# One joint score burst per chunk, keys spread by DMA, one fused gather: a change to a one-layer language-model tower

## The chip, the cores and the metric

The kernel runs on one core of one Trainium2 chip. The metric is the device time of one execution, in microseconds (us). The kernel before was timed in three runs.

## The reference

8192 tokens (64 positions x 128 sequences), 256 features, all in fp32. For each token `id`:

```python
base = emb_table[id]; dom = domain_map[id]                 # -1 for 80% of the ids
h = base + 0.1 * sum_d (dom == d) * (base @ W_exp[d].T) @ W_proj[d].T   # 8 domains, 32 wide
xn = layernorm(h)
q, k, v = xn @ Wq.T + bq, xn @ Wk.T + bk, xn @ Wv.T + bv   # 16 heads of 16
q = q / (4 * exp(beta[head]))
scores = q k^T + bias       # causal, distance a multiple of 4 and under 512
h = h + softmax(scores) v @ Wo.T + bo
xn = layernorm(h); logits = xn @ Wg + bg                   # 8 gates
h = h + (xn @ We + be) * max(softmax(logits))
```

With 64 positions and a dilation of 4, a token sees only the 16 positions of its own residue class in its own sequence. The host therefore orders the tokens so that 16 consecutive rows are one such class. Attention is then block-diagonal in blocks of 16.

## The kernel before, in words

**Tiling.** The tokens are cut into 32 chunks of 256 (two tiles t of 128). A tile has four blocks b of 32 tokens, so a block holds two classes and the mask of 32x32 is the same for all. Heads are numbered 4u + i: quad u, slot i. All weights lie in SBUF for the whole run. Full-size products take three passes (high x high, high x low, low x high) over operands that are split into a rounded high part, made by ACT (`save_hi`), and a rest, made by DVE (`save_lo`). They come in two forms: `features_out` (line 740) and `tokens_out` (line 751), 12 matmuls of 128x256 each. Transposes are at line 729.

**Staging.** `run_steps` calls each engine's `step` once for every n. In a step each stage works on the chunk n − lag. So each engine runs a hand-written order of stages of up to six different chunks, and semaphores with counts hold the engines together. PE's order (line 908 on) by stage and lag: k (2), expert-to-token projection (1), three transposes (4, 5, 0), v (2), domains (0), q (2), output (4), expert (0), scores of tile 0 (2), transpose (1), feed-forward (5), context (3), scores of tile 1 (2). PSUM has eight banks, shared between stages: the scores of tile 0 use the bank of k, those of tile 1 the bank of the base transpose and of the attention output.

**Scores.** `save_k` (ACT, line 417) writes k_t, the keys with features on partitions. `spread_k` (DVE, line 606) makes k_slots from it by four multiplications with a 0/1 column (slot_mask): slot i keeps the features of head slot i and has zeros elsewhere. `score_product` (line 837) then computes, for each block and quad, 32 queries against 4 slots x 32 keys over 64 feature rows:

```python
for b in range(BLOCKS):
    for u in range(4):
        rows = slice(64 * (u % 2), 64 * (u % 2) + 64)
        pe.matmul(ps_scores[t][32 * u:32 * u + 32, 4 * b:4 * b + 4, :],
                  q_t[c.par][rows, u // 2, cols], k_slots[c.par][rows, u // 2, :, cols])
```

The row half of the array is u % 2 and the column group is u, which makes four places. Each tile is one burst with its own semaphore. DVE masks the scores (line 613) and takes maxima (619), POOL subtracts them (336), ACT takes exponentials (449), and DVE transposes in 32x32 blocks (626).

**Context.** ACT writes v_diag from PSUM with 16 activations a chunk (line 441): the values lie block-diagonal over the quads, with a 17th column of ones that yields the sum of the probabilities, and slot i as the innermost index, so the product reads it with a stride of four. DVE clears v_diag of each parity once at the start (544) and sets the ones (547). `context_product` (856) is 32 matmuls of 128 rows x 32 columns, 68 moving columns each. `divide_context` (632, 634) divides.

**Gather.** SP loads the 256 ids of a chunk. POOL issues four indirect DMAs a chunk, two of 128 embedding rows (281) and two of 128 domains (285). It casts the domains (292), and PE spreads them over the partitions (775). `mask_experts` (DVE, 577) keeps the features of the token's own domain. SP also stores the output (266), 256 KB a chunk.

## Time and profile before

| | us |
|---|---|
| median of 3 runs (lowest, highest) | 574.35 (574.07, 574.60) |
| the profiled execution's own time | 572.66 |
| its span, first to last instruction | 570.9 |
| mean granted TensorE clock, as a share of full speed | 0.982 |

The span is the part of the profiled execution that the trace shows; its own time has 1.8 us around it. Busy times of engines overlap, so they don't add up to the span. In the rows, PE is the matmul side of TensorE and PEld its weight loads; both record two instructions for each fp32 matmul of the code (x2048 for 1024), and one for each fp32r matmul and each transpose. A matmul's recorded duration holds its way through the array, and matmuls overlap, so what one costs is read from start to start. "x32" is a run of 32 instructions. L837 is line 837 of the kernel before.

### The profile page before, as it was taken

The page shows a single profiled execution, that of the slowest core. Times are in us where ns is not written, and L with a number is a line of the kernel's source. Part 1 is how long each engine was busy: PE and PEld are TensorE (multiplying, and loading weights), DVE is VectorE, ACT ScalarE, POOL GpSimd, SP SyncE. Part 2 cuts the span into 40 slices and gives each one's busy share as a digit, 9 for nine tenths or more (in the row PEclk, how much of TensorE's full clock was granted, in tenths as well). Part 3 has the DMA queues.
Part 4 walks back from the last instruction along what each step waited for, and adds up shares of the span by engine and source line. Part 5 has one row for each costly group of instructions (what it writes and reads, how often), then busy time and mean ns, then how long its engine had stood idle before and what let it go on. Part 6 is the DMA issues. An engine that isn't in the chain of part 4 may idle for free.

```text
span 570.9 us, 19639 instructions
## 1 busy us (share of the span) xinstructions
PE 535.8 (94%) x7370; PEld 500.3 (88%) x7370; DVE 462.4 (81%) x1120; ACT 401.4 (70%) x1066; POOL 376.1 (66%) x552
## 2 busy tenths in 40 slices
PE   2569999999999999999999999999999999999973
PEld 2468999999999999999999999999999999999862
DVE  3757888888898888888988888889888888898873
ACT  3237787778777777787777777877777778777831
POOL 4456876777766767777667777766677777644420
PEclk9889999999999999999999999999999999999996
DMA  5010100101111111011111110111101101100011
GB/s 164 18 29 6 35 21 21 40 21 39 40 38 40 29 31 40 21 40 38 40 39 27 34 39 21 41 39 39 39 26 35 40 20 40 40 20 21 21 38 37
DMA packets 20995, 20.04 MB, mean 35 GB/s; under 512 B 8740, under 2 KB 18854, under 8 KB 20902
## 3 DMA queue, kind: packets, MB, share of 16 engines
q1 hardware_dynamic: 15782, 10.36, 5.9%
q0 software_dynamic: 5120, 8.43, 5.4%
q8 instruction: 60, 0.98, 0.7%
q14 instruction: 33, 0.27, 0.2%
HBM read 10.39 MB, written 8.39 MB: 33 GB/s over the span
## 4 chain that ended last, share of the span: by engine, by line
PE 89%; DVE 4%; issue 2%; POOL 2%; ACT 2%; DMA 1%; DVEq 0%; POOLq 0%
PE ps L751 31%; PE ps L740 24%; PE ps L856 12%; PE ps L837 11%; PE ps L729 10%; ACT v_diag L441 1%; POOL base L281 1%; PE ps L775 1%; DMA dom_int<-domain_map,id_sb 1%; DVE ln_raw L564 0%; POOL dom_int L285 0%; DVE v_diag L544 0%; DMA id_sb<-ids 0%; DVE wv_lo L539 0%; POOL ln_rstd L304 0%
## 5 line engine op out<-in xcount | busy, mean ns | idle before, releaser
L441 ACT ACTIVATE v_diag<-ps 32x128 f32<-32x128 f32 x512 | 136.8, 267 | 5.6
L336 POOL TENSOR_TENSOR shifted<-scores,score_max 128x512 f32<-128x512 f32 x64 | 67.2, 1049 | 38.8 <-DVE score_max L619 38.8
L281 POOL DMA_INDIRECT base<-emb_table,id_sb x64 | 68.9, 1076 | 26.8 <-issue 24.2
L388 ACT ACTIVATE xn<-h,ln_shift,ln_rstd 128x256 f32<-128x256 f32 x128 | 69.7, 597 | 8.0 <-POOL ln_shift L311 4.8
L285 POOL DMA_INDIRECT dom_int<-domain_map,id_sb x64 | 60.7, 949 | 19.5 <-issue 19.5
L856 PE MATMUL ps<-v_diag,probs_t 128*32 128x68 f32 x2048 | 70.0, 303 | 0.0
L837 PE MATMUL ps<-k_slots,q_t 64*32 64x128 f32 x2048 | 69.7, 274 | 0.0
L856 PEld LDWEIGHTS ps<-v_diag,probs_t 128*32 128x32 f32 x2048 | 60.6, 126 | 4.6 <-issue 0.3
L837 PEld LDWEIGHTS ps<-k_slots,q_t 64*32 64x32 f32 x2048 | 52.4, 107 | 11.6 <-issue 7.3
L301 POOL TENSOR_TENSOR ln_var<-ln_stat,eps 128x2 f32<-128x2 f32 x64 | 13.3, 208 | 74.0 <-DVE ln_stat L568 74.0
L395 ACT ACTIVATE base_hi<-ps 128x512 fp32r<-128x512 f32 x32 | 19.1, 598 | 57.4 <-PE ps L729 57.4
L400 ACT ACTIVATE expert_hi<-expert_t 128x512 fp32r<-128x512 f32 x32 | 20.2, 631 | 49.3 <-DVE expert_t L577 49.3
L652 DVE TENSOR_REDUCE gate_sum<-gate_exp 128x2 f32<-128x16 f32 x32 | 5.4, 170 | 59.6 <-ACT gate_exp L410 59.6
L606 DVE TENSOR_SCALAR k_slots<-k_t,const_sb 128x512 f32<-128x512 f32 x128 | 53.4, 479 | 0.0
L556 DVE TENSOR_TENSOR xn_lo<-ps,xn_hi 128x512 fp32r<-128x512 f32 x64 | 43.0, 672 | 7.5 <-ACT xn_hi L395 5.3
L304 POOL TENSOR_TENSOR ln_rstd<-ln_var,minus_half 128x2 f32<-128x2 f32 x64 | 45.6, 712 | 5.0
L564 DVE BATCH_NORM_STATS2 ln_raw<-h 128x6 f32<-128x256 f32 x128 | 47.9, 416 | 1.2
L320 POOL TENSOR_TENSOR expert_lo<-expert_t,expert_hi 128x512 fp32r<-128x512 f32 x32 | 41.9, 1309 | 6.0 <-ACT expert_hi L400 5.2
L619 DVE TENSOR_REDUCE score_max<-scores 128x16 f32<-128x512 f32 x64 | 43.5, 680 | 1.1
L626 DVE STREAM_TRANSPOSE probs_t<-probs 128x512 f32<-128x512 f32 x64 | 44.3, 694 | 0.0
L613 DVE TENSOR_TENSOR scores<-ps,const_sb 128x512 f32<-128x512 f32 x64 | 43.5, 679 | 1.0 <-PE ps L837 1.0
L740 PE MATMUL ps<-base_hi,w_exp_hi 128*128 128x256 f32 x128 | 37.4, 292 | 7.2 <-DVE base_lo L556 7.2
(122 smaller groups left out, 1889.1 us busy)
## 6 DMA issues: line engine op xcount, KB each, us to landing
out<-out_sb SPq DMA_DIRECT2D x32, 256.0 KB, 2.2
base<-emb_table,id_sb POOLq DMA_INDIRECT x64
dom_int<-domain_map,id_sb POOLq DMA_INDIRECT x64, 2.4
id_sb<-ids SPq DMA_DIRECT2D x32, 1.0 KB, 1.9
w_exp_sb<-w_exp SPq DMA_DIRECT2D x1, 256.0 KB, 2.9
w_proj_sb<-w_proj SPq DMA_DIRECT2D x1, 256.0 KB, 3.1
wq_sb<-wq SPq DMA_DIRECT2D x1, 256.0 KB, 2.9
wk_sb<-wk SPq DMA_DIRECT2D x1, 256.0 KB, 3.3
```

The costliest lines, as they stand in the source:

```text
L281: pool.indirect_dma_start(base[c.par][:, t, :], None, emb_table, bass.IndirectOffsetOnAxis(id_sb[c.par][:, t:t + 1], 0))\
L285: pool.indirect_dma_start(dom_int[c.par][:, t:t + 1], None, domain_map, bass.IndirectOffsetOnAxis(id_sb[c.par][:, t:t + 1], 0))\
L336: pool.tensor_tensor(shifted[t][:, :, :], scores[t][:, :, :], score_max[t][:, :].unsqueeze(2).to_broadcast([128, 16, BLOCK]), ALU.subtract ...
L388: last = act.activation(dst[p][:, t, :], src[:, t, :], ACT.Identity, scale=L["rstd"][p][:, t:t + 1], bias=L["shift"][p][:, t:t + 1])
L441: last = act.activation(v_diag[c.par][32 * u:32 * u + 32, :, b, u, 0:D_HEAD, :], ps_v[32 * b:32 * b + 32, :, 64 * u:64 * u + 64] .rearrang ...
L564: last = dve.bn_stats(L["raw"][p][:, t, :], src[:, t, :])
L606: last = dve.tensor_scalar(k_slots[c.par][:, :, i, :], k_t[c.par][:, :, :], slot_mask[:, i:i + 1], None, ALU.mult)
L729: last = pe.transpose(dst[:, a, t * TILE:(t + 1) * TILE], src[:, t, a * 128:(a + 1) * 128], ident)
L740: last = pe.matmul(dst[:, m, :], w[:, a, m * 128:(m + 1) * 128], src[:, a, :], start=(a == 0 and n == 0), stop=(a == HALVES - 1 and n == 2))
L751: last = pe.matmul(dst[:, t, :], src[:, a, t * TILE:(t + 1) * TILE], w[:, a, :], start=(a == 0 and n == 0), stop=(a == HALVES - 1 and n == 2))
L837: last = pe.matmul(ps_scores[t][32 * u:32 * u + 32, 4 * b:4 * b + 4, :], q_t[c.par][rows, u // 2, cols], k_slots[c.par][rows, u // 2, :, c ...
L856: last = pe.matmul(ps_ctx[32 * b:32 * b + 32, t, 4 * i:4 * i + 4, :], probs_t[c.par][t][:, 4 * b + i, :], v_diag[c.par][:, t, b, :, :, i], ...
```

## The change

- **Scores.** One burst a chunk covers both tiles. The two scores banks are now filled by block parity j = b % 2 instead of by tile. The column group is `group_of(u, b)` = u, with its last bit flipped for odd blocks. Scores wait for the spread keys and for both banks.
- **Keys.** k_t and k_slots hold features in slot-minor order (the host permutes the columns of Wq, Wk and their biases), so slot i is every fourth partition. SP moves those rows with four SBUF to SBUF DMAs a chunk. POOL clears k_slots of both parities once.
- **Context.** v_diag is laid out by block, quad, tile, slot, 17 columns, and read without a stride. POOL clears it, DVE sets the ones in 32 small writes. ACT writes it in two halves with two other stages between them.
- **Gather.** Ids come in one load. The table's rows are 257 words, 256 of embedding and one of the domain, so two gathers a chunk remain, issued at lag −1. The cast reads the row's last column.
- **Order.** PE: expert product before output product; scores after feed-forward, before context. DVE: both masks and both maxima first, of lag 3, then the division, then the last stage (now lag 6). POOL's lags are renumbered by one (its stages stood one step ahead of the other engines' before as well), both score shifts come first there and the bias addition moves from three chunks later to its own chunk's first residual. The steps run from n = −1 to 37 instead of 0 to 36.

The diff, cut to its core:

```diff
-IDS_LAG, LAST_LAG = -2, 5
+LAST_LAG = 6
 
 
 def run_steps(step):
 
-    for n in range(N_CHUNK + LAST_LAG):
+    for n in range(-1, N_CHUNK + LAST_LAG):
         step(lambda lag: Chunk(n - lag) if 0 <= n - lag < N_CHUNK else None)
+
+
+def group_of(quad, block):
+
+    return quad ^ (block % 2)
...
-        k_slots = pair("k_slots", [128, HALVES, 4, CHUNK])
-
-
-        v_diag = pair("v_diag", [128, 2, BLOCKS, 4, D_HEAD + 1, 4])
+        k_slots = pair("k_slots", [128, 4, HALVES, CHUNK])
+
+
+        v_diag = pair("v_diag", [128, BLOCKS, 4, 2, 4, PER_HEAD])
...
+            def spread_k(c):
+                if c.k < 2:
+                    sp.wait_ge(s_cleared, 2 * c.k + 1)
+                sp.wait_ge(k_saved, c.k + 1)
+                wait_past(sp, scores_done, c.k - 1)
+                for i in range(4):
+                    sp.dma_start(k_slots[c.par][i:128:4, i, :, :], k_t[c.par][i:128:4, :, :])\
+                      .then_inc(k_spread[c.par], 16)
+
             def step(chunk_of):
-                if (c := chunk_of(IDS_LAG)) is not None:
-                    load_ids(c)
+                if (c := chunk_of(2)) is not None:
+                    spread_k(c)
...
             def gather(c):
-                pool.wait_ge(ids_in[c.par], 16 * c.pair + 16)
-
+                if is_first(c):
+                    pool.wait_ge(ids_in, 16)
                 wait_past(pool, h1_saved, c.k - 1)
                 wait_past(pool, dom_cast, c.k - 1)
                 for t in range(2):
-                    pool.indirect_dma_start(base[c.par][:, t, :], None, emb_table,
-                                            bass.IndirectOffsetOnAxis(id_sb[c.par][:, t:t + 1], 0))\
+                    at = 2 * c.k + t
+                    pool.indirect_dma_start(base[c.par][:, t, :].bitcast(INT32), None, rows,
+                                            bass.IndirectOffsetOnAxis(id_sb[:, at:at + 1], 0))\
                         .then_inc(base_in[c.par], 16)
-                for t in range(2):
-                    pool.indirect_dma_start(dom_int[c.par][:, t:t + 1], None, domain_map,
-                                            bass.IndirectOffsetOnAxis(id_sb[c.par][:, t:t + 1], 0))\
-                        .then_inc(dom_in[c.par], 16)
 
             def cast_domains(c):
-                pool.wait_ge(dom_in[c.par], 32 * c.pair + 32)
+                pool.wait_ge(base_in[c.par], 32 * c.pair + 32)
                 wait_past(pool, dom_spread, c.k - 1)
-                pool.tensor_copy(dom_bf[c.par][:, :], dom_int[c.par][:, :]).then_inc(dom_cast, 1)
+                pool.tensor_copy(dom_bf[c.par][:, :], base[c.par][:, :, DIM].bitcast(INT32)).then_inc(dom_cast, 1)
+
+            def clear_spreads(p):
+
+                pool.memset(k_slots[p][:, :, :, :], 0.0).then_inc(s_cleared, 1)
+                pool.memset(v_diag[p][:, :, :, :, :, :], 0.0).then_inc(s_cleared, 1)
...
             def step(chunk_of):
+                if (c := chunk_of(3)) is not None:
+                    shift_scores(c, 0)
+                    shift_scores(c, 1)
+                if (c := chunk_of(0)) is not None:
+                    cast_domains(c)
+                if (c := chunk_of(1)) is not None:
+                    layernorm_scalars(0, c)
+                if (c := chunk_of(1)) is not None:
+                    add_output_bias(c)
+                if (c := chunk_of(-1)) is not None:
+                    gather(c)
+                    if is_first(c):
+                        clear_spreads(0)
+                        clear_spreads(1)
+                if (c := chunk_of(0)) is not None:
+                    save_expert_lo(c)
                 if (c := chunk_of(4)) is not None:
-                    shift_scores(c, 0)
-                if (c := chunk_of(1)) is not None:
-                    cast_domains(c)
-                if (c := chunk_of(4)) is not None:
-                    add_output_bias(c)
-                    shift_scores(c, 1)
-                if (c := chunk_of(2)) is not None:
-                    layernorm_scalars(0, c)
-                if (c := chunk_of(0)) is not None:
-                    gather(c)
-                if (c := chunk_of(1)) is not None:
-                    save_expert_lo(c)
-                if (c := chunk_of(5)) is not None:
                     layernorm_scalars(1, c)
...
-            def save_v_diagonal(c):
+            def save_v_diagonal(c, blocks):
 
                 act.wait_ge(v_done, c.k + 1)
                 wait_past(act, ctx_done, c.k - 1)
                 if c.k < 2:
-                    act.wait_ge(v_diag_cleared, 2 * c.k + 2)
-                for b in range(BLOCKS):
+                    act.wait_ge(v_ones, c.k + 1)
+                for b in blocks:
                     for u in range(4):
-                        last = act.activation(v_diag[c.par][32 * u:32 * u + 32, :, b, u, 0:D_HEAD, :],
+                        g = group_of(u, b)
+                        last = act.activation(v_diag[c.par][32 * g:32 * g + 32, b, u, :, :, 0:D_HEAD],
                                               ps_v[32 * b:32 * b + 32, :, 64 * u:64 * u + 64]
-                                              .rearrange("p t (d i) -> p t d i", i=4), ACT.Copy)
+                                              .rearrange("p t (i d) -> p t i d", i=4), ACT.Copy)
                 last.then_inc(v_saved, 1)
...
+            def set_v_ones(p):
+
+                dve.wait_ge(s_cleared, 2 * p + 2)
+                for g in range(4):
+                    for b in range(BLOCKS):
+                        last = dve.memset(v_diag[p][32 * g:32 * g + 32, b, group_of(g, b), :, :, D_HEAD], 1.0)
+                last.then_inc(v_ones, 1)
...
-            def spread_k(c):
-                dve.wait_ge(k_saved, c.k + 1)
-                for t in range(2):
-                    wait_past(dve, scores_done[t], c.k - 1)
-                for i in range(4):
-                    last = dve.tensor_scalar(k_slots[c.par][:, :, i, :], k_t[c.par][:, :, :],
-                                             slot_mask[:, i:i + 1], None, ALU.mult)
-                last.then_inc(k_spread, 1)
...
             def step(chunk_of):
+                if (c := chunk_of(3)) is not None:
+                    mask_scores(c, 0)
+                    mask_scores(c, 1)
+                if (c := chunk_of(3)) is not None:
+                    take_max(c, 0)
+                    take_max(c, 1)
+                if (c := chunk_of(4)) is not None:
+                    divide_context(c)
+                if (c := chunk_of(6)) is not None:
+                    best_probability(c)
+                    final_residual(c)
+                if (c := chunk_of(1)) is not None:
+                    first_residual(c)
+                if (c := chunk_of(1)) is not None:
+                    statistics(0, c, h1[c.quad])
+                if (c := chunk_of(4)) is not None:
+                    save_lo(c, ps_ctx_t, ctx_hi, ctx_lo, ctx_hi_saved, ctx_lo_saved, attn_done)
                 if (c := chunk_of(0)) is not None:
                     save_lo(c, ps_base_t, base_hi, base_lo, base_hi_saved, base_lo_saved, expert_done)
-                if (c := chunk_of(4)) is not None:
-                    save_lo(c, ps_ctx_t, ctx_hi, ctx_lo, ctx_hi_saved, ctx_lo_saved, attn_done)
-                if (c := chunk_of(2)) is not None:
-                    spread_k(c)
-                if (c := chunk_of(3)) is not None:
-                    turn_probs(c, 0)
+                    if is_first(c):
+                        split_weights(("w_proj",), (w_proj_sb,), 1)
                 if (c := chunk_of(5)) is not None:
                     save_lo(c, ps_xn2_t, xn2_hi, xn2_lo, xn2_hi_saved, xn2_lo_saved, ffn_done)
                 if (c := chunk_of(3)) is not None:
+                    turn_probs(c, 0)
                     turn_probs(c, 1)
                 if (c := chunk_of(0)) is not None:
-                    if is_first(c):
-                        split_weights(("w_proj",), (w_proj_sb,), 1)
                     mask_experts(c)
                     if is_first(c):
                         split_weights(("wq", "wk", "wv"), (wq_sb, wk_sb, wv_sb), 2)
                         split_biases()
                 if (c := chunk_of(4)) is not None:
                     second_residual(c)
-                if (c := chunk_of(2)) is not None:
-                    mask_scores(c, 0)
-                if (c := chunk_of(1)) is not None:
-                    save_lo(c, ps_xn1_t, xn1_hi, xn1_lo, xn1_hi_saved, xn1_lo_saved, v_done)
                 if (c := chunk_of(4)) is not None:
                     statistics(1, c, h2[c.quad])
+                if (c := chunk_of(1)) is not None:
+                    save_lo(c, ps_xn1_t, xn1_hi, xn1_lo, xn1_hi_saved, xn1_lo_saved, v_done)
                 if (c := chunk_of(5)) is not None:
                     shift_gate(c)
-                if (c := chunk_of(2)) is not None:
-                    take_max(c, 0)
-                if (c := chunk_of(5)) is not None:
-                    best_probability(c)
-                if (c := chunk_of(3)) is not None:
-                    divide_context(c)
-                if (c := chunk_of(2)) is not None:
-                    mask_scores(c, 1)
-                    take_max(c, 1)
-                if (c := chunk_of(5)) is not None:
-                    final_residual(c)
-                if (c := chunk_of(0)) is not None:
-                    first_residual(c)
-                    statistics(0, c, h1[c.quad])
                 if (c := chunk_of(1)) is not None:
                     if is_first(c):
-                        clear_v_diagonal(1)
+                        set_v_ones(0)
+                        set_v_ones(1)
...
-            def score_product(c, t):
+            def score_product(c):
                 pe.wait_ge(q_saved, c.k + 1)
-                pe.wait_ge(k_spread, c.k + 1)
-                wait_past(pe, scores_masked[t], c.k)
-                if t == 0:
-                    pe.wait_ge(k_saved, c.k + 1)
-                else:
-                    pe.wait_ge(base_lo_saved, at_most_all(c.k + 3))
-                    wait_past(pe, h2_saved, c.k - 1)
-
-                for b in range(BLOCKS):
-                    cols = slice(t * TILE + b * BLOCK, t * TILE + (b + 1) * BLOCK)
-                    for u in range(4):
-                        rows = slice(64 * (u % 2), 64 * (u % 2) + 64)
-                        last = pe.matmul(ps_scores[t][32 * u:32 * u + 32, 4 * b:4 * b + 4, :],
-                                         q_t[c.par][rows, u // 2, cols],
-                                         k_slots[c.par][rows, u // 2, :, cols], start=True, stop=True)
-                last.then_inc(scores_done[t], 1)
+                pe.wait_ge(k_spread[c.par], 64 * c.pair + 64)
+                pe.wait_ge(k_saved, c.k + 1)
+                for j in range(2):
+                    wait_past(pe, scores_masked[j], c.k)
+                pe.wait_ge(base_lo_saved, at_most_all(c.k + 3))
+                wait_past(pe, h2_saved, c.k - 1)
+
+                for t in range(2):
+                    for e in range(2):
+                        for j in range(2):
+                            b = 2 * e + j
+                            cols = slice(t * TILE + b * BLOCK, t * TILE + (b + 1) * BLOCK)
+                            for u in range(4):
+                                rows = slice(64 * (u % 2), 64 * (u % 2) + 64)
+                                g = group_of(u, b)
+                                m = 4 * (2 * t + e)
+                                last = pe.matmul(ps_scores[j][32 * g:32 * g + 32, m:m + 4, :],
+                                                 q_t[c.par][rows, u // 2, cols],
+                                                 k_slots[c.par][rows, :, u // 2, cols], start=True, stop=True)
+                last.then_inc(scores_done, 1)
...
-                                             probs_t[c.par][t][:, 4 * b + i, :],
-                                             v_diag[c.par][:, t, b, :, :, i], start=True, stop=True)
+                                             probs_t[c.par][b % 2][:, 4 * (2 * t + b // 2) + i, :],
+                                             v_diag[c.par][:, b, :, t, i, :], start=True, stop=True)
...
                 if (c := chunk_of(2)) is not None:
                     q_product(c)
+                if (c := chunk_of(0)) is not None:
+                    expert_product(c)
                 if (c := chunk_of(4)) is not None:
                     output_product(c)
-                if (c := chunk_of(0)) is not None:
-                    expert_product(c)
-                if (c := chunk_of(2)) is not None:
-                    score_product(c, 0)
                 if (c := chunk_of(1)) is not None:
                     turn_xn1(c)
                 if (c := chunk_of(5)) is not None:
                     feed_forward(c)
+                if (c := chunk_of(2)) is not None:
+                    score_product(c)
                 if (c := chunk_of(3)) is not None:
                     context_product(c)
-                if (c := chunk_of(2)) is not None:
-                    score_product(c, 1)
...
+    rows = np.concatenate([a["L0_tok_emb_table"].view(np.int32), a["L0_tok_domain_map"].reshape(VOCAB, 1)], 1)
+    slot_minor = np.arange(DIM).reshape(4, 4, D_HEAD).transpose(0, 2, 1).reshape(DIM)
...
```

## Rows read from the trace of the kernel before

**Rows 1.** The page: span, and busy time and share of each engine

```profile
span 570.9 us, 19639 instructions
...
PE 535.8 (94%) x7370; PEld 500.3 (88%) x7370; DVE 462.4 (81%) x1120; ACT 401.4 (70%) x1066; POOL 376.1 (66%) x552
```

**Rows 2.** By stage: window, length, busy us of PE, PEld, DVE, ACT, POOL, PEclk, DMA, GB/s

```profile
74.82:543.00 468.18, 467.71 (x6622) 440.43 (x6618) 398.23 (x974) 356.07 (x957) 325.72 (x478) 1.00 0.11 33
543.00:571.00 28.00, 14.72 (x148) 12.81 (x144) 15.39 (x42) 6.75 (x14) 4.64 (x10) 0.81 0.12 39
```

**Rows 3.** The page: the chain that ended last, by engine

```profile
PE 89%; DVE 4%; issue 2%; POOL 2%; ACT 2%; DMA 1%; DVEq 0%; POOLq 0%
```

**Rows 4.** Timeline of PE over one step; start us, us, engine line op

```profile
303.42 0.38 PE L740 MATMUL ps<-xn_hi,wk_hi 128*128 128x256 f32 x1
...
313.22 0.28 PE L740 MATMUL ps<-base_lo,w_exp_hi 128*128 128x256 f32 x1
313.34 0.28 PE L740 MATMUL ps<-base_hi,w_exp_lo 128*128 128x256 f32 x1
313.55 1.08 PE L837 MATMUL ps<-k_slots,q_t 64*32 64x128 f32 x32
314.56 0.66 PE L729 MATMUL ps<-const_sb,xn 128*128 128x128 f32 x4
...
316.60 2.16 PE L856 MATMUL ps<-v_diag,probs_t 128*32 128x68 f32 x64
318.69 1.08 PE L837 MATMUL ps<-k_slots,q_t 64*32 64x128 f32 x32
319.70 0.39 PE L740 MATMUL ps<-xn_hi,wk_hi 128*128 128x256 f32 x1
```

**Rows 5.** PE, instructions of L837 alone, windows inside one score burst

```profile
313.54:313.60 0.06, 0.05 (x4) 1.00 0.00 0
313.60:313.66 0.06, 0.06 (x4) 1.00 1.65 341
313.66:313.72 0.06, 0.06 (x8) 1.00 0.36 68
```

**Rows 6.** Weight loads of the two small-tile products, by line

```profile
L856 PEld LDWEIGHTS ps<-v_diag,probs_t 128*32 128x32 f32 x2048 | 60.6, 126 | 4.6 <-issue 0.3
L837 PEld LDWEIGHTS ps<-k_slots,q_t 64*32 64x32 f32 x2048 | 52.4, 107 | 11.6 <-issue 7.3
```

**Rows 7.** The page: three of the costliest groups, on POOL and DVE

```profile
L336 POOL TENSOR_TENSOR shifted<-scores,score_max 128x512 f32<-128x512 f32 x64 | 67.2, 1049 | 38.8 <-DVE score_max L619 38.8
...
L285 POOL DMA_INDIRECT dom_int<-domain_map,id_sb x64 | 60.7, 949 | 19.5 <-issue 19.5
...
L606 DVE TENSOR_SCALAR k_slots<-k_t,const_sb 128x512 f32<-128x512 f32 x128 | 53.4, 479 | 0.0
```

**Rows 8.** Timeline of the first microseconds, all engines

```profile
4.88 0.95 POOL L281 DMA_INDIRECT base<-emb_table,id_sb  x1 [0.30 <-issue]
5.23 1.87 DVE L544 MEMSET v_diag<- 128x2176 f32 x1 [0.40 <-issue]
...
7.16 0.47 DVE L547 MEMSET v_diag<- 32x32 f32 x4
...
10.96 0.18 POOL L292 CAST dom_bf<-dom_int 128x2 bf16<-128x2 int32 x1 [2.65 <-DMA dom_int<-domain_map,id_sb]
...
11.29 0.37 PE L775 MATMUL ps<-ident_bf,dom_bf 128*128 128x128 bf16 x2 [2.25 <-POOL dom_bf L292]
```

**Rows 9.** Timeline of PE in the third step

```profile
41.12 0.38 PE L740 MATMUL ps<-base_hi,w_exp_hi 128*128 128x256 f32 x1 [2.65 <-DVE base_lo L556]
```

**Rows 10.** The page: DMA issues, with median us to landing

```profile
out<-out_sb SPq DMA_DIRECT2D x32, 256.0 KB, 2.2
```

**Rows 11.** Timeline of ACT and SP's queue in the step of rows 4

```profile
305.09 0.84 ACT L417 ACTIVATE k_t<-ps,columns_sb 128x256 f32<-128x256 f32 x2
...
307.61 0.39 SPq L266 DMA_DIRECT2D out<-out_sb  x1
```

150 lines of the change are left out of this document (68 added, 82 removed).

## The prediction

> **What bounds the kernel now.** I read the page's busy shares first: PE is busy for 94% of the span, DVE for 81% [rows 1]. An average over stages can mislead, so the next view is the windows by stage: between 74.82 and 543.00 us PE is busy for 467.71 of 468.18 us at a granted clock of 1.00, while DVE is busy for 398.23 us (85%), ACT for 356.07 us (76%) and POOL for 325.72 us (70%) [rows 2]. PE alone has no gap there. The chain of waits agrees: 89% of the span is PE's [rows 3]. So a microsecond taken from PE's list of work in the steady part comes off the time, and one taken from DVE, ACT, POOL or SP comes off nothing as long as their queues keep up.
>
> PE's timeline over one step gives what to count with. A step is 319.70 − 303.42 = 16.28 us [rows 4]. Each of its two score bursts (32 half-instructions, since every fp32 product is recorded as two) holds PE for 1.01 us until the next product starts: 314.56 − 313.55 and 319.70 − 318.69. The context burst holds it for 318.69 − 316.60 = 2.09 us. And going from full-size products into a burst costs 313.55 − 313.34 = 0.21 us from start to start, where two full-size products stand 313.34 − 313.22 = 0.12 us apart [rows 4].
>
> Why does a score burst take 1.01 us? The windows inside it show the starts: four matmuls within the first 60 ns, none in the next 60 ns, four more in the third [rows 5]. The burst advances in rounds of four, and four is the number of array places that the code names (rows 0 or 64, columns 0, 32, 64, 96, paired so that each column group serves one row half). The weight loads give the length of a round: 107 ns each in scores, 126 ns in context [rows 6]. Loads divided by places, times the load, is 64 x 0.126/4 = 2.02 us for context (held: 2.09) and 32 x 0.107/4 = 0.86 us for scores (held: 1.01, so 0.15 us is the drain into the next form of tile). A burst is bound by its places.
>
> **The change, part by part.** (1) *Joint burst, eight places.* The new order pairs each row half with all four column groups, so 64 half-instructions can go eight at a time. The load within it is not shown by any row. The low end is 107 ns, as in today's scores. The nearest row for the new traffic is context's 126 ns: there four moving streams cross every partition, as they will with eight half-height places, while today's scores have two. I take 126 ns: 64 x 0.126/8 + 0.15 = 1.16 us, against 2.02 us for today's two bursts, a gain of 0.86 us. The low end is 64 x 0.107/8 + 0.15 = 1.01 us, the high end that only four are ever in flight: 64 x 0.107/4 + 0.15 = 1.86 us. (2) *One entry fewer.* Today PE enters small tiles from full-size products twice a step, then once: 0.21 − 0.12 = 0.09 us. Sum: 0.95 us a step. (3) *Context reads v_diag without a stride of four.* Context stays at 126 ns in my sum. Its bounds are no change and the 107 ns of scores, 64 x (0.126 − 0.107)/4 = 0.30 us a step, kept for the range. ACT's writes into v_diag stay 32x128, so I cost them at nothing; ACT's idle 24% [rows 2] hides them, and without that cover a slower write would delay the keys' copy at the head of ACT's next step.
>
> (4) *Keys spread by DMA.* Four DVE copies of 479 ns a chunk leave, 53.4 us in all [rows 7]. That is worth nothing now, DVE being no bound. The four moves of 64 KB take their place in SP's queue, with 0.39 us an issue and 2.2 us to landing for a 256 KB store [rows 10, 11]: 4 x 0.39 + 2.2 = 3.8 us. k_t is complete at 305.93 [rows 11], 2.5 us into the step; the new burst starts at 15.33 − 2.09 − 1.16 = 12.1 us. There are 9.6 us for a thing of 3.8, so I cost it at nothing. Behind SP's new wait on k_saved stands only the store of six chunks back, whose source comes free two steps later.
>
> (5) *Fused gather.* Two of four gathers a chunk leave POOL, 60.7 us in all [rows 7], and 31 id loads leave SP; neither is a bound. The fused rows are 1028 bytes, and POOL fetches them a step ahead of their use, as it does now (its lags are only renumbered), which hides them. If that cover were gone, PE's transpose of base would wait. (6) *Expert product before output product; masking earlier.* A swap of two equal blocks on PE: nothing. base_lo is wanted 1.4 us sooner, and DVE without the key copies (4 x 0.479 = 1.9 us) gives as much back.
>
> (7) *Start.* POOL now clears both k_slots and both v_diag after its first gathers: 2 x (2048 + 2176) = 8448 elements a partition. No row shows a large clear on POOL. DVE's takes 1.87 us for 2176 elements, 0.86 ns each [rows 8], which gives 7.3 us as the low end; POOL's two-input pass takes 1049 ns for 512, 2.05 ns each [rows 7], giving 17.3 us as the high end. A clear reads nothing, so I take half of POOL's own rate, 1.03 ns: 8.7 us. POOL is free of its gathers at 4.88 + 0.95 = 5.83 us, and the first domain cast stands behind the clears. Today it starts at 10.96 and PE follows at 11.29 us [rows 8]. Then PE follows at 5.83 + 8.7 + 0.5 = 15.0 us, 3.7 us later (2.3 to 12.3), and the whole start shifts, since the first expert product waits in PE's order behind it. (8) *Ones.* 32 small DVE clears at 0.47/4 us = 3.7 us replace one clear of 1.87 and four small ones (2.34 us) in the second step [rows 8]; PE waits 2.65 us for base_lo behind them [rows 9], so 1.4 us is paid. (9) One step more at the end holds only the last chunk's residual, in the same order of dependence as now: nothing.
>
> **Sum.** The gain counts where PE is full. (543.00 − 74.82)/16.28 is 28.8 steps [rows 2]; with the partly filled ones around it I count 30. 30 x 0.95 = 28.5 us less, 3.7 + 1.4 = 5.1 us more. The profiled execution took 572.66 us (span 570.9): 572.66 − 28.5 + 5.1 = 549.3 us. The median of the runs is 574.35, 1.69 us above it, so the forecast is **551.0 us**. With every term at its low end: 1.10 + 0.30 = 1.40 us a step, 42.0 us, against 3.7 us at the start: 536 us. With POOL's clears at their high end and loads of 0.17 us in the joint burst (gain 0.60 us a step): 572.66 − 18.0 + (12.3 + 1.4) + 1.69 = 570 us.
>
> **Rivals.** *A. One start per 25 ns, whatever the places (0.15).* 1.01 us less the 0.21 us of an exit is 0.80 us for 32, or 25 ns each [rows 4]. If that is a rate of issue, or if two row halves of one column group exclude each other, the joint burst takes 1.86 us: the eight places do nothing, which is the way in which the change would not do what it says. Gain 2.02 − 1.86 + 0.09 = 0.25 us a step, 7.5 us: 572.66 − 7.5 + 5.1 + 1.69 = 572.0 us (570.5 to 580.6). Against it: four starts in 60 ns are 15 ns apart or less, then a pause [rows 5], which is a place's rhythm and not an issuer's. The Trainium skill ("TensorE: Matmul & The Clock Gate", section on the 56 ns gap) says that start-to-start never drops below about 25 ns; by that rule this rival would hold, and the mean agrees with it while the single starts do not. The Trainium skill ("TensorEngine Tiling", "Restrictions and Gotchas") also says that different row tiles cannot access one PSUM bank at once. By it today's rounds could not hold four, as both row halves write one bank, so the trace speaks against it; if it held, the result would again be about this rival's.
>
> *B. Another queue takes over in part (0.09).* DVE then does both masks, both maxima and the division at the head of its step before the base copy, and PE's context transpose stands behind the division. DVE would have (398.23/28.8 − 1.9) = 11.9 us of work in a step of 15.33, so 3.4 us of room; if in-order waits use it up, I price half of the gain lost: 0.47 x 30 = 14.3 us, 565 us.
>
> *C. The spread lands late (0.10), slower.* Place: PE's wait on k_spread before the joint burst. Each move takes every fourth partition and holds 32 rows of 2 KB. A 256 KB store over 16 engines gives one engine 16 KB in at most 2.2 us, so one engine alone needs up to 8.8 us for 64 KB. With each move on an engine of its own: 1.56 + 8.8 = 10.4 us, 0.8 us late, 30 x 0.8 = 24 us, 575 us. If two moves share one engine: 19.2 us, 9.6 us late, 288 us, 839 us. It decides from 10.4 us on. For it: DMA of this shape is in no row. Against: the 9.6 us of room.
>
> **Numbers.** The forecast's own case holds 0.66, A 0.15, B 0.09, C 0.10. About 0.2% is what a measurement of this kernel can tell from no change. Faster: all of the first, B, and the half of A that a short start allows, 0.82; same 0.05 (from A); slower 0.13 (C, and A with long clears). The range 536 to 573 us takes in the forecast's bounds, B and most of A, and leaves out C and A's upper part, 0.19.
>
> **What would show it.** Right: one burst of 64 a step at the score line, about 1.0 us from first load to the context burst, eight starts before the first pause, step 15.3 us, PE above 98% in the middle, the first domain spread near 15 us. Wrong: pauses after four starts and a burst of 1.7 us or more (A); PE waiting at the transposes or at k_product for DVE (B); PE waiting at the score line for a DMA (C); a context burst below 2.0 us, which would put the time under 545 us.

## The result, and the profile after

The changed kernel takes **526.96 us** (median of 4 runs, 526.22 to 527.76) against 574.21 us (573.56 to 574.60) for the kernel before on the same chip: a ratio of 0.9196 (95% interval 0.917 to 0.9222). The forecast was 551.0 us, its range 536 to 573. The direction was right and the gain twice what was forecast, 47 us against 23. The profiled execution took 527.66 us.

The page of the changed kernel, its busy shares and its chain, which answer to [rows 1] and [rows 3]:

```profile
PE 475.6 (90%) x7370; PEld 454.4 (86%) x7370; DVE 416.2 (79%) x1014; ACT 401.0 (76%) x1066; POOL 304.8 (58%) x492
...
PE 84%; DVE 6%; POOL 4%; ACT 3%; issue 3%; DMA 0%; DVEq 0%; POOLq 0%; ACTq 0%
```

PE does the same 7370 instructions in 60.2 us less. It is still the bound, but no longer without a gap. Two windows of the changed kernel show that (columns as in [rows 2]). The first runs from its first context burst to its last, the second from there to the end:

```profile
64.58:505.49 440.91, 431.12 (x6933) 414.92 (x6929) 378.88 (x898) 370.40 (x994) 269.65 (x439) 0.99 0.17 54
505.49:525.90 20.41, 9.04 (x113) 7.87 (x112) 9.20 (x28) 4.51 (x10) 2.53 (x8) 0.90 0.11 40
```

The timeline of PE over the end of one step, to be laid beside [rows 4]:

```profile
311.21 0.28 PE L751 MATMUL ps<-wf_hi,xn_lo 128*128 128x264 f32 x1
311.43 1.16 PE L841 MATMUL ps<-k_slots,q_t 64*32 64x128 f32 x64
312.52 1.16 PE L860 MATMUL ps<-v_diag,probs_t 128*32 128x68 f32 x64
313.60 0.39 PE L740 MATMUL ps<-xn_hi,wk_hi 128*128 128x256 f32 x1
```

The joint score burst holds PE for 312.52 − 311.43 = 1.09 us; the two bursts before took 2.02. The context burst holds it for 313.60 − 312.52 = 1.08 us; before it was 2.09, with the same 64 half-instructions over the same 68 columns. So there are two gains of about one microsecond a step, and the prediction had one. Small tiles are entered once, for 311.43 − 311.21 = 0.22 us.

The windows inside the joint burst (PE, L841 alone) answer to [rows 5], and the weight loads of the two products to [rows 6]:

```profile
311.43:311.49 0.06, 0.06 (x8) 1.00 0.00 0
311.49:311.55 0.06, 0.06 (x8) 1.00 0.00 0
311.55:311.61 0.06, 0.06 (x16) 1.00 0.00 0
```

```profile
L860 PEld LDWEIGHTS ps<-v_diag,probs_t 128*32 128x32 f32 x2048 | 32.2, 108 | 8.4 <-issue 8.3
...
L841 PEld LDWEIGHTS ps<-k_slots,q_t 64*32 64x32 f32 x2048 | 28.5, 105 | 5.1 <-issue 1.0
```

A window counts the instructions that are under way in it, so the first two hold the same eight and the third those and the next eight. Before it was four, four and eight [rows 5]. So eight start together, as many as the code now names places.

Two parts of the start of the changed kernel's timeline: the clears with the first domain cast (compare [rows 8]), then POOL's wait for the output bias and what PE waits for up to the fourth step.

```profile
5.95 1.82 POOL L300 MEMSET k_slots<- 128x2048 f32 x1
7.69 1.93 POOL L301 MEMSET v_diag<- 128x2176 f32 x1
...
13.15 0.19 POOL L296 CAST dom_bf<-base 128x2 bf16<-128x2 int32 x1
...
13.49 0.37 PE L775 MATMUL ps<-ident_bf,dom_bf 128*128 128x128 bf16 x2 [4.52 <-POOL dom_bf L296]
```

```profile
32.41 1.28 POOL L338 TENSOR_TENSOR h_bo<-h,bo_sb 128x512 f32<-128x512 f32 x1 [4.77 <-ACT bo_sb L417]
...
37.50 0.58 PE L751 MATMUL ps<-w_proj_hi,expert_hi 128*128 128x256 f32 x1 [4.02 <-POOL expert_lo L329]
...
49.25 1.77 DVE L560 TENSOR_TENSOR wo_lo<-wo_sb,wo_hi 128x512 fp32r<-128x512 f32 x1
...
51.76 0.55 PE L740 MATMUL ps<-xn_hi,wk_hi 128*128 128x256 f32 x1 [3.90 <-DVE scores L616]
```

**Where the time came from.** By the two traces, the first context burst starts at 57.2 us before and at 64.58 after (7.3 later). From the first to the last of the 32 context bursts it is 491.8 us before (57.2 to 549.0) and 440.91 after, 50.9 less; and from there to the end 21.9 and 20.4, 1.5 less. 50.9 + 1.5 − 7.3 is 45.1, the spans differ by 570.9 − 525.9 = 45.0. In the middle a step went from 16.3 to 14.25 us. The loss at the start is larger than 7.3 us, since the next step is slow too: the second context burst starts at 71.69 us before and at 83.00 after, 11.3 later. From there to the end 56.3 us are won.

### The profile page after: what moved, and what is told of

The parts are those of the page before. It is cut to its first block, busy times and chain, and to the rows that moved or that the text cites. A ratio compares the mean times of both kernels' runs of the same rounds, so it can differ in the third digit from the quotient of the medians.

```text
span 525.9 us, 19543 instructions
## 1 busy us (share of the span) xinstructions
PE 475.6 (90%) x7370; PEld 454.4 (86%) x7370; DVE 416.2 (79%) x1014; ACT 401.0 (76%) x1066; POOL 304.8 (58%) x492
## 4 chain that ended last, share of the span: by engine, by line
PE 84%; DVE 6%; POOL 4%; ACT 3%; issue 3%; DMA 0%; DVEq 0%; POOLq 0%; ACTq 0%
PE ps L751 34%; PE ps L740 26%; PE ps L729 10%; PE ps L860 6%; PE ps L841 6%; ACT v_diag L453 1%; POOL base L289 1%; PE ps L775 1%; DVE ln_raw L576 1%; POOL v_diag L301 1%; POOL k_slots L300 1%; ACT xn_hi L407 1%; POOL ln_rstd L313 1%; DVE h L601 1%; ACT q_t L440 1%
## 5 line engine op out<-in xcount | busy, mean ns | idle before, releaser
L289 POOL DMA_INDIRECT base<-rows,id_sb x64 | 63.9, 998 | 17.2 <-issue 14.2
L589 DVE SCALAR_TENSOR_TENSOR expert_t<-dom_row,const_sb,ps 128x256 f32<-128x256 f32 x64 | 27.9, 477 | 31.0 <-PE ps L740 31.0
L740 PE MATMUL ps<-xn_hi,wk_hi 128*128 128x256 f32 x128 | 40.2, 314 | 8.0 <-DVE scores L616 6.7
L338 POOL TENSOR_TENSOR h_bo<-h,bo_sb 128x512 f32<-128x512 f32 x32 | 41.6, 1301 | 4.8 <-ACT bo_sb L417 4.8
L729 PE MATMUL ps<-const_sb,xn 128*128 128x128 f32 x256 | 38.9, 275 | 5.2 <-ACT xn L400 3.1
L751 PE MATMUL ps<-w_proj_hi,expert_hi 128*128 128x256 f32 x128 | 37.6, 293 | 5.6 <-POOL expert_lo L329 5.6
L407 ACT ACTIVATE ctx_hi<-ps 128x512 fp32r<-128x512 f32 x32 | 19.2, 601 | 28.7 <-PE ps L729 28.6
L751 PE MATMUL ps<-wf_hi,xn_hi 128*128 128x264 f32 x128 | 39.7, 310 | 1.4 <-DVE xn_lo L568 1.4
L407 ACT ACTIVATE xn_hi<-ps 128x512 fp32r<-128x512 f32 x64 | 38.1, 595 | 3.3 <-PE ps L729 2.3
L860 PEld LDWEIGHTS ps<-v_diag,probs_t 128*32 128x32 f32 x2048 | 32.2, 108 | 8.4 <-issue 8.3
```

The lines of the kernel that those rows point to most:

```text
L289: pool.indirect_dma_start(base[c.par][:, t, :].bitcast(INT32), None, rows, bass.IndirectOffsetOnAxis(id_sb[:, at:at + 1], 0))\
L407: act.activation(hi[c.par][:, :, :], psum, ACT.Copy).then_inc(saved, 1)
L729: last = pe.transpose(dst[:, a, t * TILE:(t + 1) * TILE], src[:, t, a * 128:(a + 1) * 128], ident)
L740: last = pe.matmul(dst[:, m, :], w[:, a, m * 128:(m + 1) * 128], src[:, a, :], start=(a == 0 and n == 0), stop=(a == HALVES - 1 and n == 2))
L751: last = pe.matmul(dst[:, t, :], src[:, a, t * TILE:(t + 1) * TILE], w[:, a, :], start=(a == 0 and n == 0), stop=(a == HALVES - 1 and n == 2))
L860: last = pe.matmul(ps_ctx[32 * b:32 * b + 32, t, 4 * i:4 * i + 4, :], probs_t[c.par][b % 2][:, 4 * (2 * t + b // 2) + i, :], v_diag[c.par] ...
```

## The experiments

In the expectations PE is also TensorE, DVE VectorE, ACT ScalarE and POOL GpSimd. Each ratio is to the kernel before on the same chip. Its median there was 572.7 us for experiments 1 to 4, 573.65 for 5, 8, 9 and 12, and 574.53 for 6, 7, 10 and 11. A difference to the changed kernel's 526.96 us is one of medians from different chips; where it is small it is given by the ratios too.

**1. The stride of four put back** into the changed kernel, and nothing else:

```diff
-        v_diag = pair("v_diag", [128, BLOCKS, 4, 2, 4, PER_HEAD])
+        v_diag = pair("v_diag", [128, BLOCKS, 4, 2, PER_HEAD, 4])
...
-                                             v_diag[c.par][:, b, :, t, i, :], start=True, stop=True)
+                                             v_diag[c.par][:, b, :, t, :, i], start=True, stop=True)
```

> The changed kernel with one thing undone: v_diag keeps the slot innermost, so the context product again reads its 68 moving columns with a stride of four elements. Theory (the stride sets the pace of the context burst, which fell from 2.09 to 1.09 us a step): the burst is back at about 2.1 us, the step at 15.25 us instead of 14.25, the time at 527 + 31 = 558 us, and the loads of the context product at 126 ns instead of 108. Rival (the burst is faster because of the new order of work or of the pairing of blocks and quads): it stays at 1.1 us, the time at 527.

Measured: 557.78 us, ratio 0.9721 (0.9664 to 0.9779). Its PE timeline and the loads of the context product:

```profile
312.43 1.16 PE L841 MATMUL ps<-k_slots,q_t 64*32 64x128 f32 x64
313.52 2.19 PE L860 MATMUL ps<-v_diag,probs_t 128*32 128x68 f32 x64
315.64 0.39 PE L740 MATMUL ps<-xn_hi,wk_hi 128*128 128x256 f32 x1
```

```profile
L860 PEld LDWEIGHTS ps<-v_diag,probs_t 128*32 128x32 f32 x2048 | 60.9, 127 | 6.5 <-issue 6.3 <-ACT v_diag L453 0.2
```

The context burst is back at 315.64 − 313.52 = 2.12 us, and the joint burst stays at 1.09. The stride alone is worth 557.78 − 526.96 = 30.8 us (30.1 by the ratios).

**2. A stride of two**, the changed kernel with the slots interleaved in pairs:

```diff
-        v_diag = pair("v_diag", [128, BLOCKS, 4, 2, 4, PER_HEAD])
+        v_diag = pair("v_diag", [128, BLOCKS, 4, 2, 2, PER_HEAD, 2])
...
-                                             v_diag[c.par][:, b, :, t, i, :], start=True, stop=True)
+                                             v_diag[c.par][:, b, :, t, i // 2, :, i % 2], start=True, stop=True)
```

> The changed kernel with pairs of slots interleaved in v_diag, so the context product reads with a stride of two elements (8 bytes). If the cost grows in steps with the stride: the burst lies between 1.1 and 2.1 us, near 1.6, the time near 543 us. If anything but neighbours costs the full price: 2.1 us and 558 us. If a stride of two is free: 1.1 us and 527 us.

Measured: 528.35 us, ratio 0.9223 (0.9169 to 0.9278). Its PE timeline:

```profile
311.53 1.29 PE L860 MATMUL ps<-v_diag,probs_t 128*32 128x68 f32 x64
312.75 0.39 PE L740 MATMUL ps<-xn_hi,wk_hi 128*128 128x256 f32 x1
```

The burst holds PE for 1.22 us, 0.14 more than without a stride, where a stride of four costs 1.04. So the cost doesn't grow in step with the distance: where two fp32 values of each 16 bytes are read the pace is nearly full, where one is, it is half. The Trainium skill ("Advanced Engine Details and Errata", "SBUF Cachelines") says just that: SBUF is read by lines of 16 bytes, and at least two hits on a line are needed to hide the access. The trace agrees, with 1.22 against 2.12 us, and by this rule the term for the stride would not have been nothing in the forecast.

**3. Four places** in the changed kernel's joint burst, with `group_of` not flipping the group for odd blocks:

```diff
-    return quad ^ (block % 2)
+    return quad
```

> The changed kernel with the column group equal to the quad in all blocks, so the joint burst has four places instead of eight. Theory (places bound the burst, 109 ns a round): 16 rounds instead of 8, the burst's start to the context burst 1.95 us instead of 1.09, the step about 15.1 us, the time 527 + 30 x 0.87 = 553 us. Rival (the joint burst is fast for another reason, as the number of matmuls that one burst may overlap): 527 us.

Measured: 547.64 us, ratio 0.955 (0.9498 to 0.9602). Its PE timeline, then the window over the first 0.44 us of the burst, and the same window of the changed kernel below it:

```profile
305.37 1.95 PE L841 MATMUL ps<-k_slots,q_t 64*32 64x128 f32 x64
307.25 1.15 PE L860 MATMUL ps<-v_diag,probs_t 128*32 128x68 f32 x64
...
305.37:305.81 0.44, 0.44 (x16) 1.00 0.00 0
```

```profile
311.43:311.87 0.44, 0.44 (x32) 1.00 0.00 0
```

Four rounds of 110 ns in either kernel, of four or of eight. The burst holds PE for 1.88 us, the eight places are worth 547.64 − 526.96 = 20.7 us (20.3 by the ratios).

**4. The kernel before with the slot outer**, so that only its context burst changes:

```diff
-        v_diag = pair("v_diag", [128, 2, BLOCKS, 4, D_HEAD + 1, 4])
+        v_diag = pair("v_diag", [128, 2, BLOCKS, 4, 4, D_HEAD + 1])
...
-        "wq": a["L0_attn_Wq"].T, "wk": a["L0_attn_Wk"].T, "wv": wv_in_quad_order, "wo": in_ctx_order,
+        "wq": a["L0_attn_Wq"].T, "wk": a["L0_attn_Wk"].T, "wv": a["L0_attn_Wv"].T, "wo": in_ctx_order,
```

> The kernel before with one thing changed: v_diag laid out with the 17 columns innermost, read without a stride of four. Theory (stride): the context burst falls from 2.09 to about 1.1 us, the step from 16.3 to 15.3 us, the time to 574.3 - 31 = 543 us. Rival (the stride needs the new order to matter): 574 us.

Measured: 569.7 us, ratio 0.9947 (0.9917 to 0.9976). The burst did shrink to 1.08 us, and yet all but 3 us of the 30 are missing: a step is still 16.3 us. The waits between 100 and 500 us (waiting line, who ended it: us in total, times, longest):

```profile
ACT expert_hi L400 <- DVE expert_t L577: 54.1, 25, 2.2
DVE gate_sum L652 <- ACT gate_exp L410: 52.6, 25, 2.1
...
PE ps L751 <- DVE ctx_lo L556: 9.8, 24, 0.4
```

PE now waits for DVE, DVE waits 2.1 us each step for ACT, and ACT waits 2.2 us each step for DVE. The same pair is in the kernel before, in the same window, where PE hides it:

```profile
DVE gate_sum L652 <- ACT gate_exp L410: 50.3, 24, 2.1
...
ACT expert_hi L400 <- DVE expert_t L577: 37.5, 25, 1.6
```

Here is why DVE waits, in the timelines of ACT and DVE in the kernel before:

```profile
314.60 0.63 ACT L400 ACTIVATE expert_hi<-expert_t 128x512 fp32r<-128x512 f32 x1 [1.44 <-DVE expert_t L577]
...
315.75 4.45 ACT L441 ACTIVATE v_diag<-ps 32x128 f32<-32x128 f32 x16
320.23 0.22 ACT L410 ACTIVATE gate_exp<-gate_shift 128x16 f32<-128x16 f32 x1
```

```profile
317.61 0.17 DVE L644 TENSOR_TENSOR gate_shift<-ps,gate_max 128x16 f32<-128x16 f32 x1
...
320.47 0.17 DVE L652 TENSOR_REDUCE gate_sum<-gate_exp 128x2 f32<-128x16 f32 x1 [2.10 <-ACT gate_exp L410]
```

The gate's exponentials could start at 317.8, but stand behind sixteen writes of the value diagonal until 320.23. DVE's 2.1 us of waiting puts everything behind it late, expert_t of the next step among it, for which ACT waits in its turn (1.44 us, just ahead of the sixteen writes). That is a ring of DVE and ACT whose length happens to be PE's own 16.3 us.

**5. The ring cut late**: experiment 4 with the gate's sum and the last residual moved one step later (lag 6), ahead of DVE's other work:

```diff
+                if (c := chunk_of(6)) is not None:
+                    best_probability(c)
+                    final_residual(c)
```

> The kernel before with v_diag read without a stride (as in e2_before_slot_outer, whose context burst fell to 1.08 us while its step stayed at 16.31 us) and with the gate's sum and the last residual taken one step later, first in DVE's step. Theory (a ring of DVE and ACT, closed by DVE's wait of 2.1 us for the gate's exponentials behind ACT's 16 writes of v_diag, holds the step of the kernel before at 16.3 us beside PE): the ring is cut, PE's 1.0 us comes through, the step is 15.3 us, the time about 543 us. Rival (the ring is closed elsewhere, or DVE's sheer work holds the step): the step stays near 16.3, the time near 570 us.

Measured: 557.37 us, ratio 0.9731 (0.969 to 0.9772); a step took 15.8 to 16.0 us, less than half of the expected gain of 1.0 us. PE has a new wait, for the last residual at the head of DVE's step, between 100 and 500 us:

```profile
PE ps L774 <- DVE out_sb L662: 10.9, 25, 0.6
```

This left open whether it was the ring, or some other limit half as long. The next two settle it.

**6. The ring cut on ACT**: experiment 4 with the sixteen writes in two halves and the exponentials between them.

```diff
-                    save_v_diagonal(c)
+                    save_v_diagonal(c, 0)
                 if (c := chunk_of(5)) is not None:
                     gate_exponentials(c)
+                if (c := chunk_of(2)) is not None:
+                    save_v_diagonal(c, 1)
```

> The kernel before, with the value slot outer (so that the context burst reads without stride, as in e2_before_slot_outer) and ScalarE's sixteen writes of the value diagonal in two halves of eight, with the gate's exponentials between them. Theory (the kernel before is held by two things at once, TensorE's 16.3 us of work and a ring of VectorE and ScalarE of the same length, in which VectorE waits 2.1 us a step for the exponentials behind the sixteen writes): the exponentials come 2.2 us earlier, the ring shrinks by up to 1.8 us, and TensorE's 1.0 us a step shows: a step of 15.3 to 15.5 us, 542 to 549 us in all, and VectorE's wait for the exponentials falls under 0.6 us. Rival (the ring is another one, and the layout was never worth more than the 4 us that e2_before_slot_outer gave): 565 to 570 us.

Measured: 541.18 us, ratio 0.943 (0.9399 to 0.9461). PE's timeline over one step of it, ACT's timeline, and the window 100 to 500 us (columns as in [rows 2]):

```profile
299.36 1.16 PE L860 MATMUL ps<-v_diag,probs_t 128*32 128x68 f32 x64
...
314.61 1.16 PE L860 MATMUL ps<-v_diag,probs_t 128*32 128x68 f32 x64
```

```profile
313.75 2.20 ACT L442 ACTIVATE v_diag<-ps 32x128 f32<-32x128 f32 x8
315.95 0.21 ACT L410 ACTIVATE gate_exp<-gate_shift 128x16 f32<-128x16 f32 x1
```

```profile
100.00:500.00 400.00, 399.85 (x6083) 378.10 (x6081) 371.68 (x897) 327.43 (x874) 286.26 (x439) 1.00 0.12 35
```

The step is 314.61 − 299.36 = 15.25 us, which is 16.3 less the 1.01 to 1.04 of the stride, and PE is full again. The theory had said 542 to 549 us, and the time lies 0.8 us under that. DVE is busy for 93% here, with its key copies in place, and PE doesn't wait for it.

**7. The same cut in the kernel before alone**, with its stride:

> The kernel before with ScalarE's sixteen writes in two halves and the gate's exponentials between them, and nothing else (value slot innermost, context burst with its stride). Theory (TensorE's own work is 16.3 us a step, so the shorter ring alone gives nothing): 571 to 575 us, the step 16.3 us, VectorE's wait for the exponentials gone or moved to another line. Rival (the ring was the bound, and TensorE only followed): 10 us or more faster, 540 to 562 us.

Measured: 572.14 us, ratio 0.9948 (0.9916 to 0.9981), and a step of 16.3 us. DVE's wait for the exponentials is gone from its list of waits, and PE is busy for all of the window:

```profile
100.00:500.00 400.00, 400.00 (x5686) 376.61 (x5685) 350.21 (x836) 306.11 (x815) 275.40 (x419) 1.00 0.12 35
```

So neither edit alone is worth more than 5 us, and both together 33. The kernel before had two limits of one length, and the busy shares named one.

**8. Keys spread by DVE** in the changed kernel, with the four masked copies back in the place of the four DMAs:

```diff
-                for i in range(4):
-                    sp.dma_start(k_slots[c.par][i:128:4, i, :, :], k_t[c.par][i:128:4, :, :])\
...
+                for i in range(4):
+                    last = dve.tensor_scalar(k_slots[c.par][:, i, :, :], k_t[c.par][:, :, :],
+                                             slot_mask[:, i:i + 1], None, ALU.mult)
```

> The changed kernel with the keys spread by four DVE multiplications again instead of four DMAs (the mask column now marks every fourth partition). Theory (what left DVE made room for the shorter step): DVE has 12.4 us of work in a step of 14.25 us, with the copies 14.3 us, and it now sets the step at 14.5 to 15.2 us: 535 to 557 us. Rival, the prediction's own costing (the copies' place is worth nothing, as PE is the bound): 527 us.

Measured: 562.89 us, ratio 0.9821 (0.9783 to 0.9859), 35.9 us slower than the changed kernel. The window 100 to 500 us of this kernel, and PE's largest wait in it:

```profile
100.00:500.00 400.00, 370.30 (x5811) 352.03 (x5809) 381.25 (x866) 315.08 (x843) 251.28 (x380) 1.00 0.12 36
```

```profile
PE ps L753 <- DVE expert_t L579: 27.4, 25, 1.4
```

DVE is busy for 95% and PE waits for it. A step is 314.96 to 330.65, 15.7 us, by the starts of two context bursts, 1.4 us more than the changed kernel's. There is a collision in it, which the timelines of DVE and POOL and the list of this one line (min/median/max) show:

```profile
306.83 2.70 DVE L609 TENSOR_SCALAR k_slots<-k_t,const_sb 128x512 f32<-128x512 f32 x4
...
307.72 1.53 POOL L328 TENSOR_TENSOR h_bo<-h,bo_sb 128x512 f32<-128x512 f32 x1
...
L609 DVE TENSOR_SCALAR k_slots<-k_t,const_sb x128: 473/479/1532, 41.9 to 523.9; 128x512 f32<-128x512 f32 x128
```

The last of the four copies takes 1.5 us in place of 0.48 while POOL's bias addition runs beside it, in 28 of the 32 chunks. By an estimate from these rows, DVE's work without that meeting would be 381.25 / 25.5 steps − 1.0 = 13.9 us, just under the step of 14.25. So the experiment shows that copies in this place cost 1.4 us a step. How much would stay with the copies placed elsewhere wasn't tried.

**9. The domains gathered by themselves**, two more gathers a chunk on POOL in the changed kernel:

```diff
+                for t in range(2):
+                    at = 2 * c.k + t
+                    pool.indirect_dma_start(dom_int[c.par][:, t:t + 1], None, domain_map,
+                                            bass.IndirectOffsetOnAxis(id_sb[:, at:at + 1], 0))\
```

> The changed kernel with the domains gathered by two indirect DMAs of their own again (the rows keep their 257 words). POOL is busy for 62% of a step of 14.25 us, 8.9 us, and gets 2 x (0.95 + 0.3) = 2.5 us more. Theory (POOL has room): 527 us, within 2 us, the domain cast in the first step some 2 us later. Rival (POOL's queue delays the rests of expert_t, which PE waits for): the step is longer by up to 1 us, up to 557 us.

Measured: 530.23 us, ratio 0.9232 (0.9191 to 0.9273), whose interval overlaps with the changed kernel's. The difference is 3.3 us, or 2.1 by the ratios, and the medians alone do not tell it from nothing. The traces show where it would lie. PE waits 7.3 us for the first domain cast, 4.5 in the changed kernel, but this doesn't last: the second context burst starts at 82.32 us against 83.00. From there to the last one it is 425.45 us against 422.49, 3.0 more. Two thirds of that are in the joint burst:

```profile
311.71 1.29 PE L847 MATMUL ps<-k_slots,q_t 64*32 64x128 f32 x64
312.93 1.16 PE L866 MATMUL ps<-v_diag,probs_t 128*32 128x68 f32 x64
```

Here it holds PE for 1.22 us, and in 22 of the 31 bursts after the first it is over 1.13 us, in the changed kernel in 4 of 31. PE hardly waits for another engine there (2.0 us in all between 100 and 500 us). So in these two traces the kernel with two more gathers loses some 0.1 us a step, mostly through the length of a PE burst. Why the burst is longer, and whether it is so in every execution, stays open.

**10 to 12. The start.** One moves the four clears behind the first expert_lo on POOL (10), one does the rounding of wf and the splitting of wo and wf in the second step (11), and one does both and lets expert_lo of the second chunk go ahead of the bias addition of the first (12). The core of 11:

```diff
                         save_output_bias()
-                if (c := chunk_of(2)) is not None:
-                    if is_first(c):
                         round_weights(("wf",), (wf_sb,), s_setup_v, 10)
...
                         fold_feed_forward_bias()
-                if (c := chunk_of(2)) is not None:
-                    if is_first(c):
                         split_weights(("wo",), (wo_sb,), 5)
-                if (c := chunk_of(3)) is not None:
-                    if is_first(c):
                         split_weights(("wf",), (wf_sb,), 6)
```

> The changed kernel with the four clears of the spreads moved on GpSimd behind the first chunk's expert_lo (so that the first domain cast comes some 5 us earlier) and nothing else. If the late first spread of the domains costs what the prediction said (3.7 us): 523 to 524 us. Theory (GpSimd's wait for the output bias in the second chunk and the splits of wo and wf come after it and take most of the gain back): the gain is under 2 us, 525 to 527 us.

Measured: 528.51 us, ratio 0.9215 (0.9183 to 0.9246): no gain. The first domain cast now comes at 7.62 us, but the clears run from 17.40 to 25.21 us, ahead of the second chunk's cast, and PE waits for that one instead:

```profile
25.58 0.40 PE L775 MATMUL ps<-ident_bf,dom_bf 128*128 128x128 bf16 x2 [4.61 <-POOL dom_bf L296]
```

> The changed kernel with the rounding and splitting of wo and wf in the second step on ScalarE and VectorE, not in the third and fourth, and nothing else. Theory (the split of wo stands ahead of the first score masks, that of wf ahead of the second ones, and TensorE waits 3.9 and 2.8 us there): 2 to 5 us faster than the changed kernel, 522 to 525 us. Rival (the second step becomes as much longer, since the splits then stand ahead of its residual): 526 to 529 us.

Measured: 520.73 us, ratio 0.9062 (0.9036 to 0.9089), 6.2 us faster than the changed kernel (7.7 by the ratios).

> The changed kernel with three things of its start moved: POOL's clears after the first rest of expert_t instead of before the first domain cast (2.2 us), the first chunk's bias addition behind the rest of expert_t on POOL (it waits for a bias from ACT; 3.7 us of PE's wait), and the rounding and splitting of the output and feed-forward weights in the second step, where ACT and DVE stand idle, instead of ahead of the first two score masks (1.8 us each). Theory (the start explains why the whole gain is 45 us and not 57): the first context burst at about 55 instead of 64.6 us, the time 527 - 9.4 = 517.5 us. Rival (the start hides these behind other waits): over 524 us.

Measured: 519.08 us, ratio 0.9056 (0.9015 to 0.9097). PE's timelines around the first score masks, of 11 and then of 12:

```profile
49.97 0.36 PE L734 MATMUL ps<-xn_hi,wk_hi 128*128 128x256 f32 x1 [2.21 <-DVE scores L614]
...
61.92 1.16 PE L854 MATMUL ps<-v_diag,probs_t 128*32 128x68 f32 x64
```

```profile
58.30 1.16 PE L856 MATMUL ps<-v_diag,probs_t 128*32 128x68 f32 x64
```

PE's wait for the first masks falls from 3.90 to 2.21 us, and the first context burst comes at 61.92 and at 58.30 us in place of 64.58. The second bursts, where the start's loss is complete, start at 75.92 and 72.29 in place of 83.00 (71.69 in the kernel before). So kernel 12 has made up nearly all of the 11.3 us. Experiment 10 does not show what the clears cost: it moved PE's wait for them from the first chunk to the second, and no run is without it. Kernel 12 has the second burst 3.6 us earlier than 11, and by the ratios is no faster: in the traces 1.4 us of it are given back up to the last context burst and 0.7 behind it, and 1.6 remain. Both are faster than the changed kernel and the kernel before. The bias addition alone was not tried.

## Why the prediction was wrong, point by point

**What bounds the kernel.** Half right. PE was a bound: with the ring cut, PE alone held the old step (experiment 7). But "a microsecond taken from PE comes off the time" was false for that kernel: a microsecond taken from PE alone came off nothing (experiment 4), since DVE and ACT waited for each other in a ring of the same length. The change contains the cure without saying so: ACT writes the diagonal in halves with other stages between, the gate's sum comes a step later, and DVE has 1.9 us a step less to do. The halves alone were enough in the kernel before (experiment 6); which of the three the changed kernel needs was not tried. The prediction counted the halves as nothing, and looked at busy shares (85% and 76% [rows 2]), which a ring of waits does not fill.

**(1) and (2), the joint burst.** Right that eight places work at once, and nearly right in size: 1.09 us where 1.16 was taken, and with the entry saved about 1.02 us a step against the 0.95 in the sum. That loads divided by places came so near is luck, as (3) shows: a load of scores (105 ns) and a round's 128 columns (110 ns) are of about one length. All three rivals fell: a round holds eight (A), PE's waits for DVE between 100 and 500 us are 3.5 us in all (B), and it does not wait at the score line (C). The Trainium skill ("TensorE: Matmul & The Clock Gate", section on the 56 ns gap) has a floor of about 25 ns from start to start; it does not hold here: 64 starts fit into 1.09 us, 17 ns each at most. Nor did the rule of the Trainium skill ("TensorEngine Tiling (Array Packing)", "Restrictions and Gotchas") against two row tiles on one PSUM bank hold anything back: by the code's order each round of eight has both row halves on both banks.

**(3), the stride: the step that failed.** It stood as no change, bounded by 0.30 us; it measured 2.09 − 1.08 = 1.01 us a step, and 30.8 us in all. The fault was to take the length of a burst as loads divided by places, times the load. For context that would give 64 x 0.108/4 = 1.73 us after the change, and 1.08 came: a load of 108 ns is longer than what one round then takes (1.08/16 = 0.07 us at most), so loads overlap with products, and the load isn't the pace. The pace is the columns': a round of scores took 110 ns for 128 columns in either number of places, 0.86 ns each, and 16 rounds of 68 columns at that pace are an estimated 0.94 us, beside 1.08 held with the drain. With this pace for a guide, context's old 2.09 us for 68 columns was already twice too long in the rows of before ([rows 4], set against its score bursts), and asked for a cause. The text did name the sign, "a context burst below 2.0 us, which would put the time under 545 us", and the time did come under it; but the range priced the stride at 0.30 us at the most, by the same load over places.

**(4), keys.** The DMA side was right, by the page's list of DMA issues, which answers to [rows 10]:

```profile
k_slots<-k_t SPq DMA_DIRECT2D x128, 64.0 KB, 1.9
```

In the timeline of the step above, SP issues the four moves from 301.97 on in 2.37 us, and the last lands 1.9 us later, at 306.2: 4.3 us where 3.8 were taken, and some 5 us before the burst at 311.43. "That is worth nothing" was right for the step of 15.33 us that the prediction foresaw: the kernel of experiment 6 keeps the copies, and PE is full at 15.25. It was wrong for the step that came: at 14.25 us the copies in DVE's order of experiment 8 cost 1.4 us a step.

**(5), (6), (9)** at nothing. For the gather (5) this is open: it costs PE no wait, but in the steady part the trace of experiment 9 is 3.0 us longer than the changed kernel's. The others show no wait of PE there, where PE's largest between 100 and 500 us is 3.5 us in all for DVE's context. The last part is 1.5 us shorter, not longer.

**(7) and (8), the start.** The clears ran at the low end, 1.93 us for 2176 elements or 0.89 ns each, and the first domain cast came 2.2 us later and not 3.7; what that costs in the end no run shows, experiment 10 having only moved it. The 32 small writes take 1.2 us in all, where 3.7 were taken. Yet the start lost 11.3 us up to the second context burst, against 5.1 us in the sum: POOL's bias addition now stands ahead of expert_lo (4.77 us of waiting), and the splits of wo and wf stand ahead of the first masks, since these moved up in DVE's order. The prediction costed the masks' move in the steady part alone. The kernel of experiment 11 reaches the second context burst 7.1 us earlier, that of 12 10.7 us earlier.

**The sum with what was measured**: from the second context burst to the end, the trace of experiment 1 is 31.0 us longer than the changed kernel's and that of experiment 3 22.3 us; 28 steps by 0.09 for the entry are an estimated 2.5 more. That makes 55.8 of the 56.3 us won there, and less the 11.3 us of the start it is 44.5, where the spans differ by 45.0. By the medians the same terms are 30.8 + 20.7 + 2.5 = 54.0 against 47.2. The step that the forecast counted 30 times held for 28 or so.

## What to carry to other kernels

Before taking work from a full engine, look in the list of waits for two other engines that wait for each other every step: such a ring may be as long as the full engine's work, and then neither edit alone shows anything. A one-time job that is moved behind one wait may only hold up the next one (experiment 10), so look at the wait list of the run before calling the job free. Set the time of each burst against its columns, and ask of one that is twice too long how it reads its operand. And follow every moved stage through the first steps too, where one-time work stands ahead of it.
